# State-space layers: next batch's products ahead of each read-out wait, copies a step later, first drive on VectorE, last batch's norm in front

**Trace summary.** One profiled execution on the slowest core, in us unless ns is written; L12 is line 12 of the kernel. 1 busy time (PEld: TensorE's weight loads), 2 busy tenths in 40 slices (PEclk: granted clock), 3 DMA queues, 4 the chain that ended last, 5 costly groups with the idle time before them and its releaser, 6 DMA issues. The chain is left out here.

```text
span 2769.6 us, 29539 instructions
## 1 busy us (share of the span) xinstructions
PE 2313.0 (84%) x9664; PEld 1001.0 (36%) x9664; DVE 1745.0 (63%) x2473; ACT 1191.3 (43%) x2367; POOL 616.0 (22%) x610
## 2 busy tenths in 40 slices
PE   8999999677399989779987799677779978867777
PEld 3333334322122244454553344232234456322233
DVE  5666665578877545543645645688864556488885
ACT  3555653178277721313422343444425422344442
POOL 1111120323111100211010100455530031165551
PEclk9999999889699989988679899888799999988889
DMA  3000000122000020000000000211100000011110
GB/s 149 1 1 1 1 1 1 22 41 31 1 1 1 1 92 0 1 1 1 1 1 0 0 0 0 69 54 61 54 8 1 1 1 2 24 61 60 55 46 15
DMA packets 18822, 59.67 MB, mean 22 GB/s; under 512 B 2224, under 2 KB 8432, under 8 KB 17648
## 3 DMA queue, kind: packets, MB, share of 16 engines
q1 hardware_dynamic: 17808, 57.01, 6.6%
q10 hardware_dynamic: 864, 0.79, 0.2%
HBM read 50.12 MB, written 1.31 MB: 19 GB/s over the span
## 5 line engine op out<-in xcount | busy, mean ns | idle before, releaser
L3659 POOL TENSOR_TENSOR l_drive<-l_du,l_bsb 128x1024 f32<-128x1024 f32 x128 | 302.4, 2371 | 195.6 <-DVE l_state L3440 193.6
L3440 DVE TENSOR_TENSOR_SCAN l_state<-l_decay,l_drive 128x1024 f32<-128x1024 f32 x128 | 292.8, 2288 | 68.9 <-ACT l_decay L3406 55.6
L3282 PE MATMUL l_py<-l_read,w_const 128*128 128x512 f32 x512 | 290.9, 698 | 0.0
L402 ACT ACTIVATE l_probs<-l_psp,l_stats 128x512 f32<-128x512 f32 x256 | 173.1, 683 | 150.4 <-DVE l_stats L412 150.4
L263 POOL TENSOR_TENSOR l_nx_small<-l_nx_small,w_const 128x4 f32<-128x4 f32 x44 | 46.5, 1056 | 820.2 <-DVE l_nx_small L257 820.2
L3268 PE MATMUL l_pc<-l_parts,l_spread 96*128 96x512 bf16 x128 | 55.7, 435 | 173.8 <-DVE l_read L3450 172.1
L3406 ACT ACTIVATE l_decay<-l_delta,l_a 128x511 f32<-128x511 f32 x256 | 164.0, 680 | 81.6 <-DVE l_state L3440 81.4
L1278 DVE TENSOR_REDUCE l_tops<-l_ring 128x2 f32<-128x1024 f32 x128 | 151.5, 1221 | 45.6 <-PE l_ring L1269 45.2
L410 DVE TENSOR_REDUCE l_stats<-l_psp 128x2 f32<-128x1024 f32 x128 | 156.2, 1221 | 35.6 <-PE l_psp L364 35.1
L718 DVE SCALAR_TENSOR_TENSOR l_product<-l_psu,w_gated,l_first 128x512 f32<-128x512 f32 x104 | 78.1, 751 | 133.8 <-ACT l_first L692 133.5
L1350 ACT ACTIVATE l_shared<-l_ring 128x512 f32<-128x512 f32 x256 | 138.9, 598 | 49.4 <-PE l_ring L1340 49.2
(11 more groups left out here) (576 smaller groups left out, 4424.8 us busy)
## 6 DMA issues: line engine op xcount, KB each, us to landing
l_bsb<-l_rows SPq DMA_DIRECT2D x64, 512.0 KB, 3.5
l_stack<-l_parts SPq DMA_DIRECT2D x84, 64.0 KB
w_gated<-in_gated SPq DMA_DIRECT2D x1, 3297.5 KB, 12.3
w_mha<-in_mha SPq DMA_DIRECT2D x1, 2568.5 KB, 13.4
w_ssm<-in_ssm SPq DMA_DIRECT2D x2, 1171.0 KB, 16.3
w_moe<-in_moe SPq DMA_DIRECT2D x1, 2248.0 KB, 18.4
w_const<-in_const SPq DMA_DIRECT2D x1, 1325.0 KB, 7.7
x<-x_in SPq DMA_DIRECT2D x1, 1024.0 KB, 5.0
```

What stands on the lines that cost most here:

```text
L402: act.activation(probs[:, s % 4, i, :], psp[:, s % 2, i, :], ACT.Exp, bias=stats[:, s % 4, 1, i:i + 1], scale=scale, accum_out=stats[:, s ...
L3282: mm = pe.matmul(py[:, t, :], eye, read[:, k % 2, t, :], start=False, stop=k % NS == NS - 1, skip_group_check=True)
L3440: dve.tensor_tensor_scan(state[:, k % 2, :, :].rearrange("p t s -> p (t s)"), decay[:, k % 2, :, :].rearrange("p t s -> p (t s)"), drive[: ...
L3659: pool.tensor_tensor(drive[:, k % RING, :, :], du[:, :, :], bsb[:, k // 2 % RING, k % 2, :].unsqueeze(1).to_broadcast([P, CT, S]), ALU.mult)\
```

**Starting point.**

| | before |
|---|---|
| time, median of 3 (lowest to highest) | 2786.97 us (2784.44 to 2788.79) |
| profiled execution: time, span | 2771.81 us, 2769.6 us |
| busy TensorE, VectorE, ScalarE, GpSimd | 2313.0, 1745.0, 1191.3, 616.0 us |
| mean granted TensorE clock | 0.909 |
| scans of both layers (L3440) | 128, 292.8 us busy |
| drives of both layers (L3659) | 128, 302.4 us busy |

**Computes.**

```python
xz = layernorm(x) @ in_proj_w.T
xi, z = xz[..., :di], xz[..., di:]
u = silu(causal_conv4(xi, conv_w) + conv_b)            # depthwise, 4 taps
dtr, Bc, Cc = split(u @ x_proj_w.T, [64, 16, 16])
delta = softplus(dtr @ dt_proj_w.T + dt_proj_b)
A = -exp(A_log)
def step(h, d_t, b_t, c_t, u_t):                       # over 512 tokens
    h = exp(d_t[:, :, None] * A) * h + (d_t * u_t)[:, :, None] * b_t[:, None, :]
    return h, einsum('bdn,bn->bd', h, c_t)
y = (ys + u * D) * silu(z)
x = x + y @ out_proj_w.T
```

**Patch.** TensorE calls `between` before `spread_c` and `add_up` of the same step instead of after them. ScalarE's copies of the next batch (`raw_x`, `copy_low`, `magnitude` and the softplus) come one state later, and VectorE's `split_parts`, `add_positive` and `finish` follow. The second projection of delta moves from state 9 to 8. The first batch's z tiles are copied by VectorE and get their silu at state 6 as the others do; the exponential of `a_log` moves ahead of the softplus. VectorE makes both `du` tiles and the first drive of the layer; GpSimd begins with the second. The last batch's norm of layer 10 moves ahead of the loop, into `py`'s first tile.

```diff
@@ next norm of the last batch, and waits
-        late = NextNorm(L, front[:, :], last=True, shared=nx)
+        late = NextNorm(L, py[:, 0, :], last=True, shared=nx)
...
@@ def between
-                if n in (7, 9):
-                    project_delta(pe, b + 1, (n - 7) // 2)
+                if n in (7, 8):
+                    project_delta(pe, b + 1, n - 7)
...
-                if b == 0 and last_in:
-                    if n == 10:
-                        pe.wait_ge(L["soft_abs"].sem, L["soft_abs"].at(1, CT))
-                        pe.wait_ge(L["soft_pos"].sem, L["soft_pos"].at(1, CT))
-                        late.centre(pe, B - 1)
-                    if n == 11:
-                        late.var(pe, B - 1)
-                    if n == 13:
-                        late.spread(pe, B - 1)
...
@@ TensorE
+                if last_in:
+                    late.centre(pe, B - 1)
                 for t in range(CT):
                     pe.wait_ge(L["taps"].sem, L["taps"].at(0, t + 1))
                     project_x(pe, 0, t, (0, 1, 2, 3))
+                    if last_in and t == 0:
+                        late.var(pe, B - 1)
+                project_low(pe, 0)
                 for t in range(CT):
                     project_z(pe, 0, t)
-                project_low(pe, 0)
+                if last_in:
+                    late.spread(pe, B - 1)
...
                 for k in range(PAIRS):
                     b, n = divmod(k, NS)
+                    between(pe, b, n)
                     if k + 1 < PAIRS:
                         spread_c(pe, k + 1)
                     if b and n == 0:
                         for t in range(CT):
                             add_skip(pe, b, t)
                     add_up(pe, k)
-                    between(pe, b, n)
...
@@ ScalarE
+                if last_in:
+                    late.square(act, B - 1)
                 for t in range(CT):
                     silu_x(act, 0, t)
-                for t in range(CT):
-                    silu_z(act, 0, t)
                 copy_low(act, 0)
+                act.activation(a[:, :, :], w("a_log").rearrange("p (t n) -> p t n", t=CT), ACT.Exp)\
+                    .then_inc(L["a_exp"].sem, 1)
...
-                        if n == 3:
+                        if n == 4:
                             raw_x(act, b + 1)
...
-                        if n == 8:
+                        if n == 9:
                             copy_low(act, b + 1)
-                        if n in (9, 11):
-                            magnitude(act, b + 1, (n - 9) // 2)
-                            positive_part(act, b + 1, (n - 9) // 2)
-                        if n == 11:
+                        if n in (10, 11):
+                            magnitude(act, b + 1, n - 10)
+                            positive_part(act, b + 1, n - 10)
+                        if n == 12:
                             for t in range(CT):
                                 soft_exp(act, b + 1, t)
-                        if n == 12:
+                        if n == 13:
                             for t in range(CT):
                                 soft_log(act, b + 1, t)
-                        if n == 13 and b == 0 and last_in:
-                            late.square(act, B - 1)
-                    if n == 6 and b:
+                    if n == 6:
                         for t in range(CT):
                             silu_z(act, b, t)
...
@@ VectorE
+                for t in range(CT):
+                    dve.wait_ge(L["zps"].sem, L["zps"].at(0, t + 1))
+                    dve.tensor_copy(zs[:, 0, t, :], z_bank(0, t)).then_inc(L["zraw"].sem, 1)
...
-                dve.tensor_tensor(du[:, 1, :], delta[:, 0, 1, :], u[:, 1, :], ALU.mult).then_inc(L["du"].sem, 1)
+                for t in range(CT):
+                    dve.tensor_tensor(du[:, t, :], delta[:, 0, t, :], u[:, t, :], ALU.mult).then_inc(L["du"].sem, 1)
...
+                dve.tensor_tensor(drive[:, 0, :, :], du[:, :, :], bsb[:, 0, 0, :].unsqueeze(1).to_broadcast([P, CT, S]),
+                                  ALU.mult).then_inc(L["drive_first"].sem, 1)
...
-                        if n == 8:
+                        if n == 9:
                             split_parts(dve, b + 1)
-                        if n in (12, 13):
-                            add_positive(dve, b + 1, n - 12)
-                        if b and n == 13:
+                        if n == 13:
+                            for t in range(CT):
+                                add_positive(dve, b + 1, t)
+                        if b and n == 14:
                             finish(dve, b - 1)
```

More of the change, by code:

```diff
@@ L3157, in state_space @@
               rows_out=16, bsb0=16, bsb1=16, bsb2=16, rows_c=NS, zeroed=1,
-              decay=2 * NS, drive=NS, state=NS, read=NS, summed=NS,
+              decay=2 * NS, drive=NS, drive_first=1, state=NS, read=NS, summed=NS,
               gated=CT, projected=1, done=1)
@@ L3202, in project_z @@
                 pe.wait_ge(L["soft_pos"].sem, L["soft_pos"].at(b, CT))
-            if b == 1 and t == 0 and last_in:
-                pe.wait_ge(L["in_xn"].sem, L["in_xn"].at(0, 1))
             if b >= 2 and t == 0:
@@ L3207, in project_z @@
             if b and t:
-                pe.wait_ge(L["zraw"].sem, L["zraw"].at(b - 1, t))
+                pe.wait_ge(L["zraw"].sem, L["zraw"].at(b, t))
             if b == B - 1 and last_in:
@@ L3219, in project_x @@
             if taps[0] == 0 and b >= 2 and t == 0:
-                pe.wait_ge(L["zraw"].sem, L["zraw"].at(b - 2, CT))
+                pe.wait_ge(L["zraw"].sem, L["zraw"].at(b - 1, CT))
             if taps[0] == 0 and b and t:
@@ L3275, in add_skip @@
             else:
+                if last_in:
+                    pe.wait_ge(L["in_xn"].sem, L["in_xn"].at(0, 1))
                 pe.wait_ge(L["skip_diag"].sem, L["skip_diag"].at(0, t + 1))
@@ L3309, in between @@
                 if n == 2:
-                    pe.wait_ge(L["zraw"].sem, L["zraw"].at(b - 1, CT))
+                    pe.wait_ge(L["zraw"].sem, L["zraw"].at(b, CT))
                     nx.centre(pe, 0)
@@ L3347, in silu_z @@
         def silu_z(act, b, t):
[L3348 to L3353, removed]
+            act.wait_ge(L["zraw"].sem, L["zraw"].at(b, t + 1))
+            act.activation(zs[:, b % 2, t, :], zs[:, b % 2, t, :], ACT.Silu).then_inc(L["zs"].sem, 1)
         def silu_x(act, b, t):
@@ L3436, in scan @@
             dve.wait_ge(L["decay"].sem, L["decay"].at(0, CT * (k + 1)))
-            dve.wait_ge(L["drive"].sem, L["drive"].at(0, k + 1))
+            if k:
+                dve.wait_ge(L["drive"].sem, L["drive"].at(0, k))
+            else:
+                dve.wait_ge(L["drive_first"].sem, L["drive_first"].at(0, 1))
             if k >= 2:
@@ L3505, in _ @@
                     soft_exp(act, 0, t)
-                act.activation(a[:, :, :], w("a_log").rearrange("p (t n) -> p t n", t=CT), ACT.Exp)\
-                    .then_inc(L["a_exp"].sem, 1)
                 for t in range(CT):
@@ L3555, in _ @@
                         .then_inc(L["skip_diag"].sem, 1)
+                if last_in:
+                    late.keep(dve, B - 1)
+                    late.eps(dve, B - 1)
+                    late.diag(dve, B - 1)
                 split_parts(dve, 0)
+                if last_in:
+                    late.scale(dve, B - 1)
                 for t in range(CT):
@@ L3560, in _ @@
                         .then_inc(L["soft_pos"].sem, 1)
-                dve.wait_ge(L["zs"].sem, L["zs"].at(0, CT))
+                for t in range(CT):
+                    dve.wait_ge(L["zps"].sem, L["zps"].at(0, t + 1))
+                    dve.tensor_copy(zs[:, 0, t, :], z_bank(0, t)).then_inc(L["zraw"].sem, 1)
+                dve.wait_ge(L["zraw"].sem, L["zraw"].at(0, CT))
                 dve.wait_ge(L["soft_pos"].sem, L["soft_pos"].at(0, CT))
@@ L3569, in _ @@
                 dve.wait_ge(L["u"].sem, L["u"].at(0, CT))
-                dve.tensor_tensor(du[:, 1, :], delta[:, 0, 1, :], u[:, 1, :], ALU.mult).then_inc(L["du"].sem, 1)
+                for t in range(CT):
+                    dve.tensor_tensor(du[:, t, :], delta[:, 0, t, :], u[:, t, :], ALU.mult).then_inc(L["du"].sem, 1)
+                dve.wait_ge(L["du"].sem, L["du"].at(0, CT))
+                dve.wait_ge(L["bsb0"].sem, L["bsb0"].at(0, 16))
+                dve.tensor_tensor(drive[:, 0, :, :], du[:, :, :], bsb[:, 0, 0, :].unsqueeze(1).to_broadcast([P, CT, S]),
+                                  ALU.mult).then_inc(L["drive_first"].sem, 1)
                 for k in range(PAIRS):
@@ L3636, in _ @@
                         if j >= RING:
-                            sync.wait_ge(L["drive"].sem, L["drive"].at(0, 2 * (j - RING + 1)))
+                            sync.wait_ge(L["drive"].sem, L["drive"].at(0, 2 * (j - RING + 1) - 1))
+                            sync.wait_ge(L["drive_first"].sem, L["drive_first"].at(0, 1))
```

(11 more changed lines are left out.)

**Estimate beforehand.** VectorE's scan and read-out, a step of about 3.5 us, were taken to set the pace. Savings of 43 (scans' waits) + 13 (residual, splits) + 2 (first drive, product order) + 3 (norm) = 61 us gave 2725 us, between 2703 and 2758.

**After the run.** The edit saved 3.0% of the run time.

The changed kernel takes 2693.76 us (median of 4 runs, 2687.37 to 2697.71) against 2785.7 us before (2768.69 to 2788.79, one more run of before among them). The ratio is 0.9699 with a 95% interval of 0.9664 to 0.9734: 74 to 94 us of 2785.7 are gone.

What follows compares the result with a forecast made beforehand.

Steps and rivals of the forecast that it cites:

- what bounds the stretch: Both layers' 128 steps: VectorE's 2288 ns scan and 1195 ns read-out set the pace; ScalarE's waits are not its own work.
- each product would be ready within about a microsecond of its copy: TensorE's next-batch products, issued one step earlier with ScalarE's copies one step later, are ready within about 1 us of the copies.
- the step that took 43 of the 55.6 us: Scans' 55.6 us wait for ScalarE's decays: 43 us should go, some staying at the step with both silus and table loads.
- Two of VectorE's waits: VectorE's waits for the residual (4.3 us a layer) and splits (13.3 less 8.58) mostly go: 13 us for two layers.
- the small parts: First drive on VectorE and products ahead of the delta projection: 1 us a layer; last batch's norm leaving one loop: 3 us.
- the way to lose: Late products hold the read-out row, stopping VectorE about 4 us at six places a batch: 70 us more, 2855 us; slower: 0.07.

**Why the prediction was right in direction and too small.**

**The main cause.** Before, ScalarE stood behind TensorE's products for the next batch with its own decays queued behind them, and the scans on VectorE, which set the pace, waited 55.6 us for those decays. The change gives each product a lead over its copy, and that wait falls to 1.0 us. With products and copies both put back and all the rest of the change kept, the scans waited 57.5 us again, the two layers took 653.6 of their 659.3 us, and the run time was that of the kernel before (ratio 1.0016, 0.9997 to 1.0036). With the new order of the products alone the layers took 589.7 us, with the later copies alone 609.0, with both 576.15.

The granted clock of TensorE in layer 10 rose too, from 0.86 to 0.91, but at the place read here it is not what shortens the wait. At the convolution's first tile, in the loop of layer 10's third batch, ScalarE waited 8.36 us with both parts put back, 5.03 with the later copies alone, 5.88 with the new order alone and 1.38 with both, and in all four kernels TensorE ran there at a granted clock of 1.00 and took 1.87 us for the last four matrix products. The lines with both parts put back, then those after the change:

```profile
1917.63 1.87 PE L3225 MATMUL l_front<-xn,l_w_taps 128*128 128x510 f32 x4
...
1919.54 0.69 ACT L3336 ACTIVATE l_u<-l_front,w_ssm 128x512 f32<-128x512 f32 x1 [8.36 <-PE l_front L3225]
```

```profile
1886.40 1.87 PE L3225 MATMUL l_front<-xn,l_w_taps 128*128 128x510 f32 x4
...
1888.31 0.69 ACT L3336 ACTIVATE l_u<-l_front,w_ssm 128x512 f32<-128x512 f32 x1 [1.38 <-PE l_front L3225]
```

**Right: what bounds the stretch.** The forecast said that VectorE's scan and read-out set the pace and that ScalarE's waits were not its own work. The busy times of scans and read-outs stayed within 0.3 us; the two layers became 83.1 us shorter, and VectorE's idle time in them fell by 85.6 us. It also said that each product would be ready within about a microsecond of its copy: after the change ScalarE waited 1.37 to 2.83 us at the convolution's first tile and no more than 1 us at any other copy for the next batch.

**Wrong: the step that took 43 of the 55.6 us.** The forecast counted on 43 us of the scans' wait for ScalarE and kept 12.6 us back for the step at which ScalarE loads a table, makes the silus of the convolution and of z and loads the table of the exponential again; 54.6 us went, and 1.0 us is left in all. The trace before could have bounded what that step keeps. There the scan behind it waited 1.21 us in the loops of the second and third batch of each layer, 4.8 us together, and ScalarE's wait of 1.75 us for the second convolution was a part of it:

```profile
1860.53 2.29 DVE L3440 TENSOR_TENSOR_SCAN l_state<-l_decay,l_drive 128x1024 f32<-128x1024 f32 x1 [1.21 <-ACT l_decay L3406]
```

ScalarE after the change, at that step in the loop of layer 10's second batch (timeline):

```profile
1829.70 1.30 ACT L3393 ACTIVATE l_decay<-l_delta,l_a 128x511 f32<-128x511 f32 x2 [2.23 <-DVE l_state L3430]
1831.02 1.28 ACT L3349 ACT_TABLE_LOAD   x1
1832.31 0.63 ACT L3349 ACTIVATE l_u<-l_u 128x512 f32<-128x512 f32 x1
1832.85 0.67 ACT L3351 ACTIVATE l_u<-l_front,w_ssm 128x512 f32<-128x512 f32 x1
1833.42 1.14 ACT L3340 ACTIVATE l_zs<-l_zs 128x512 f32<-128x512 f32 x2
1834.57 1.28 ACT L3393 ACT_TABLE_LOAD   x1
1835.87 2.52 ACT L3393 ACTIVATE l_decay<-l_delta,l_a 128x511 f32<-128x511 f32 x4
```

Loads and silus take 1835.87 - 1831.02 = 4.85 us, and the four decays behind run without a pause; the scan at 1837.98 that needs them starts with no wait. The trace before also showed what a lateness costs: in the loop of layer 10's third batch ScalarE waited 8.36, 7.83 and 7.89 us at three products and VectorE behind only 3.62, 2.71 and 4.57 us (the second at the split). The first of the three:

```profile
1919.61 0.69 ACT L3345 ACTIVATE l_u<-l_front,w_ssm 128x512 f32<-128x512 f32 x1 [8.36 <-PE l_front L3227]
...
1921.52 2.29 DVE L3440 TENSOR_TENSOR_SCAN l_state<-l_decay,l_drive 128x1024 f32<-128x1024 f32 x1 [3.62 <-ACT l_decay L3406]
```

So 3.3 to 5.1 us of lateness is swallowed. The step with both silus makes the next decays late by 1835.87 - 1829.70 - 3.53 = 2.6 us, 3.53 us being a step: less than that, once ScalarE waits for no product. The Trainium skill ("ScalarE: Activation LUTs", section "What ACT_TABLE_LOAD costs") gives 1283 ns for a load and about 1380 ns of drain on top, 2.66 us for each switch; the load agrees with the rows here, the drain doesn't show: the load starts 0.02 us behind the decays, and the next activation 1.29 us after the load's start.

**Wrong: terms that were not counted.** Two of VectorE's waits were put at 13 us: that of the residual, its addition to `x`, for TensorE's projection, and that of the splits, which cut the low-rank projection into bf16 parts, for ScalarE's copy. From the kernel with both parts undone to the full change, the splits' wait fell from 24.0 to 14.4 us (what is left is ahead of the loops) and the residual's from 13.0 to 7.2: 15.4 us, so the waits were well judged. But the splits' first casts, which no longer wait, now run into GpSimd (4.3 to 11.3 us busy), which leaves 8.4 us of the term. Two gains were put at nothing. The next layer's norm of the finished batches goes through the same queue: its copies waited 6.8 us with both parts undone and not at all after, its scaling 4.9 and 2.6 us. And the two additions to delta, now side by side, run clear of GpSimd: 18.8 us busy for sixteen with both undone, 10.3 after. Against that read-outs and gating wait 3.2 us more. All of the scans' idle time fell by 54.2 us (66.4 to 12.2). Scans 54.2, splits 9.6, residual 5.8, norm 9.1, additions 8.5, less 7.0 and 3.2: 77.0, against 653.58 - 576.15 = 77.4 us in the layers' spans. The forecast had 43 + 13 = 56 for the same part.

**Right in sum, by luck: the small parts.** The first drive with the work ahead of the loop was put at 1 us a layer, and the last batch's norm, which only layer 10 has, at 3 us: 5 us. With both parts of the lead undone the two layers took 5.7 us less than before. Layer 14 gave 2.73 of it, all ahead of its first scan (28.09 to 25.33 us from the start of the tap products), nearly three times its 1 us. Layer 10 gave 2.95: its loop became 2.16 us shorter, but with the norm's work now ahead of it the stretch up to the first scan only 0.79. Set against the layer without that norm, an estimate of what the move gave is 2.95 - 2.73 = 0.2 us and not 3. No run has the norm's move or the first drive alone.

**Not seen: the way to lose.** It was feared that products ahead of the read-out's row would hold VectorE up, by some 70 us. Read-outs waited 4.1 us in all 128 steps, 1.6 of it for TensorE's row.

**The two parts don't add up, and why.** Alone, the order is worth 653.6 - 589.7 = 63.9 us and the later copies 44.6; together 77.4, not 108.5. At the convolution's first tile, above, the order takes 2.5 us off ScalarE's wait of 8.36 and the later copies 3.3, where a step is 3.53 us; since some 3.3 to 5.1 us of lateness is swallowed anyway, either lead already takes most of what the scans wait, and that can't go twice. What the copies missed is also clear: the silus had not been moved, and ScalarE waited there 2.26 us for a convolution. With the silus one state later too, and TensorE's order as before, the layers took 595.2 us and the scans waited 3.8, in one execution.

What stays open: the medians of the run times differ by 92 us, the two profiled spans by 84.0 and the two layers in them by 83.1. Where the other 8 us come from isn't shown; the layers ahead of layer 10, which the change doesn't touch, differed by up to 25 us between profiles. The interval of the ratio, 74 to 94 us, holds all three.

**What to carry to other kernels.**

When an engine that feeds the bottleneck also copies products for the next stage, read its waits from the trace and set each against the lateness that the bottleneck swallows: the product need only come early by the difference, and either the producer's order or the copy's place can give it. Check every product by itself, the unmoved ones too. And when a wait is shown to come from queueing and not from work, take all of it into the sum unless a row shows what would keep some of it; then list every other wait behind the same queue.

**What the runs showed of the hardware that was not expected.**

**A short cast can be made four times longer by GpSimd.** The cast that begins a split took 0.41 us where GpSimd was idle, and 1.75 us in the loop after the change. VectorE, then GpSimd, in the same stretch after:

```profile
1786.09 1.75 DVE L3406 CAST l_parts<-l_low 32x512 bf16<-32x512 f32 x1
1787.87 0.68 DVE L3408 TENSOR_TENSOR l_low<-l_low,l_parts 32x512 f32<-32x512 f32 x1
```

```profile
1785.20 2.36 POOL L3665 TENSOR_TENSOR l_drive<-l_du,l_bsb 128x1024 f32<-128x1024 f32 x1 [1.18 <-DVE l_state L3430]
```

The drive ends at 1787.56 and the cast at 1787.84: it ended 0.28 us after the drive. Scans and read-outs, which take one operand from PSUM, kept 2.29 and 1.2 us beside the drives. The Trainium skill ("SBUF — State Buffer", section "SBUF: two separate sides") says that VectorE and GpSimd share a pair of ports that whichever starts first holds for a whole instruction, and that VectorE needs it with two SBUF inputs, against a GpSimd instruction that reads SBUF, or in a two-port mode. The rows agree: an addition to delta, two SBUF inputs, took 2.02 us beside a drive and 0.68 us without one. The split's cast has one SBUF input; whether it runs in a two-port mode no run here shows. The first tap products of layer 10 took 1.29 us for two when GpSimd's cast of `spread16` had come to stand behind the norm's power, 2.99 us before; in layer 14, where that cast kept its place, they took 3.03 us in both kernels. In layer 10 the cast now met a product of the norm (L270), which took 2.35 us beside it.

**The clock after a wait.** In the run with TensorE's order changed alone, TensorE waited 5.21 us for a read-out, and the stretch behind (1807.7 to 1815 us) ran at the lower of its two clock levels, 1.2 of 2.4 GHz: granted clock 0.50 in the windows view, whose columns are the stretch, its length, the busy time of TensorE, its weight loads, VectorE, ScalarE and GpSimd, the granted clock, and the DMA engines' share and GB/s. The four sum products took 3.62 us there:

```profile
1807.70:1815.00 7.30, 7.24 (x10) 2.51 (x11) 6.28 (x4) 1.41 (x4) 4.93 (x3) 0.50 0.18 60
```

```profile
1807.76 0.61 PE L3266 MATMUL l_pc<-l_parts,l_spread 96*128 96x512 bf16 x1 [5.21 <-DVE l_read L3440]
...
1808.15 3.62 PE L3282 MATMUL l_py<-l_read,w_const 128*128 128x512 f32 x4
```

From 1795 to 1802 us, at a granted clock of 1.00, the same four took 1.88 us. The next batch's delta product behind them took 2.07 us there, and ScalarE waited 5.89 us for it; in the other five such places of the two layers the product took 1.12 to 1.32 us and ScalarE waited 4.41 to 5.15 us. Over layer 10 the granted clock rose from 0.86 before to 0.91 after; the runs don't separate what that gave in all. The windows of layer 10, before and after:

```profile
1733.60:2061.80 328.20, 237.21 (x512) 95.77 (x512) 262.81 (x193) 139.60 (x209) 166.54 (x76) 0.86 0.15 52
```

```profile
1727.80:2016.10 288.30, 224.68 (x512) 91.39 (x512) 264.20 (x197) 141.24 (x209) 164.22 (x74) 0.91 0.17 59
```

TensorE's busy time falls by 12.5 us with the same 512 records, VectorE's stays (262.8 and 264.2 us): the 40 us that the layer lost are VectorE's idle time, which fell from 65.4 to 24.1 us.
